# Memory loop: the update of w10 in two instructions, and z0 split at the same place

### What is the reference?

```python
q = l2norm(x @ Wq)
def step(carry, x_t):                      # 16 steps, one per row of the image
    params, mom = carry                    # params: ((w1_0, w2_0), (w1_1, w2_1)) for each of 8 images
    k = l2norm(x_t @ Wk);  v = x_t @ Wv
    lr, forget, eta = gates of x_t         # one number each per image
    g = grad(mean((mlp(params, k) - v) ** 2))
    new_mom = eta * mom - lr * g
    new_params = params * (1 - forget) + new_mom
# mlp: for w1, w2 in params:  h = h + gelu(h @ w1) @ w2
out = mlp(mean over images of the last params, q)
```

### Which lines change?

`updated_w10` issues two instructions in place of one: the first for pairs 0 and 1, the second for pairs 2 and 3, each with 256 columns and each with its own signal. So `w10_new` counts two per step, and everyone who waits for it waits for doubled counts. TensorE waits for the first of the two, issues the four matmuls of pairs 0 and 1, waits for the second, and issues the four of pairs 2 and 3. GpSimd and the code behind the loop wait for both.

```diff
@@ GpSimd, start
-            pool.tensor_copy(by_pair(w10), par("w1_0").unsqueeze(1).broadcast_to([P, J, E1])).then_inc(sem("w10_new"), 1)
+            pool.tensor_copy(by_pair(w10), par("w1_0").unsqueeze(1).broadcast_to([P, J, E1])).then_inc(sem("w10_new"), 2)
@@ GpSimd, loop
-                kept_channels(q10, w10, "w10_new", t + 1)
+                kept_channels(q10, w10, "w10_new", 2 * t + 2)
@@ VectorE, updated_w10
-                dve.tensor_tensor(by_pair(w10), momentum(3), by_pair(q10), ALU.add).then_inc(sem("w10_new"), 1)
+                for pairs in (slice(0, 2), slice(2, J)):
+                    dve.tensor_tensor(by_pair(w10)[:, pairs], momentum(3, pairs), by_pair(q10)[:, pairs], ALU.add).then_inc(sem("w10_new"), 1)
@@ TensorE, loop
-                def by_halves(bank, col, w, x):
-                    for j in range(J):
+                def by_halves(bank, col, w, x, pairs=range(J)):
+                    for j in pairs:
                         for h in range(2):
 ...
@@
-                pe.wait_ge(sem("w10_new"), t + 1)
-                by_halves(4, 0, w10, k_now).then_inc(sem("z0_done"), 1)
+                pe.wait_ge(sem("w10_new"), 2 * t + 1)
+                by_halves(4, 0, w10, k_now, range(0, 2))
+                pe.wait_ge(sem("w10_new"), 2 * t + 2)
+                by_halves(4, 0, w10, k_now, range(2, J)).then_inc(sem("z0_done"), 1)
@@ TensorE, behind the loop
-            pe.wait_ge(sem("w10_new"), NS + 1)
+            pe.wait_ge(sem("w10_new"), 2 * NS + 2)
```

### What did one profiled run look like?

One profiled execution on the slowest core, in us unless ns is written; L12 is line 12 of the kernel. 1 busy time (PEld: TensorE's weight loads), 2 busy tenths in 40 slices (PEclk: granted clock), 3 DMA queues, 4 the chain that ended last, 5 costly groups with the idle time before them and its releaser, 6 DMA issues.

```text
span 314.9 us, 8701 instructions
## 1 busy us (share of the span) xinstructions
PE 279.6 (89%) x3340; PEld 187.3 (59%) x3347; DVE 221.4 (70%) x440; ACT 145.2 (46%) x354; POOL 151.8 (48%) x255
## 2 busy tenths in 40 slices
PE   8798799999999999999999999979886776899982
PEld 3234557777777777777787777743333563446642
DVE  0826666767676776767767676773778699889995
ACT  2004666554564546654565545614130842178511
POOL 9400047778877787778877787730000166200000
PEclk9999999999999999999999999999999978999998
DMA  7000000000000000000000000000000000000001
GB/s 269 40 0 2 0 1 2 0 0 0 0 0 0 0 0 0 0 0 0 0 0 0 0 0 0 0 4 0 0 2 0 0 2 0 1 2 0 0 2 67
DMA packets 875, 3.11 MB, mean 10 GB/s; under 512 B 96, under 2 KB 96, under 8 KB 864
## 3 DMA queue, kind: packets, MB, share of 16 engines
q1 hardware_dynamic: 864, 2.96, 2.6%
HBM read 2.44 MB, written 0.52 MB: 9 GB/s over the span
## 4 chain that ended last, share of the span: by engine, by line
PE 68%; DVE 23%; ACT 4%; issue 4%; POOL 1%; DVEq 0%; POOLq 0%; ACTq 0%
PE ps L1128 16%; PE ps L1110 9%; PE ps L1119 9%; PE ps L1138 6%; DVE arena_mem L766 4%; PE ps L1315 3%; PE ps L1346 2%; PE ps L988 2%; DVE arena_att L850 2%; PE ps L1194 2%; PE ps L1013 2%; PE ps L1239 2%; DVE uf L870 2%; PE ps L1354 1%; ACT act_u L474 1%
## 5 line engine op out<-in xcount | busy, mean ns | idle before, releaser
L988 PE MATMUL ps<-zero 128*128 128x512 bf16 x133 | 35.0, 408 | 4.6 <-DVE uf L870 2.7
L342 POOL TENSOR_TENSOR arena_mem<-arena_mem,keep_e 128x512 f32<-128x512 f32 x32 | 34.3, 1073 | 0.0
L351 POOL TENSOR_TENSOR arena_mem<-arena_mem,keep_d 128x512 f32<-128x512 f32 x32 | 33.2, 1039 | 0.0
L759 DVE TENSOR_TENSOR arena_mem<-ps,arena_mem 128x512 f32<-128x512 f32 x49 | 32.0, 681 | 0.0
L484 ACT ACTIVATE arena_mem<-ps 128x512 f32<-128x512 f32 x48 | 28.7, 597 | 7.1 <-PE ps L1128 5.0
L1128 PE MATMUL ps<-const_sb,arena_mem 128*128 128x128 f32 x192 | 31.5, 287 | 0.0
L988 PEld LDWEIGHTS ps<-zero 128*128 128x128 bf16 x139 | 13.5, 104 | 23.8 <-issue 8.2
L474 ACT ACTIVATE act_u<-ps 128x128 f32<-128x128 f32 x32 | 8.9, 278 | 34.9 <-PE ps L1110 34.9
L1119 PE MATMUL ps<-act_u,arena_mem 128*64 128x16 f32 x512 | 20.6, 211 | 2.3
L1119 PEld LDWEIGHTS ps<-act_u,arena_mem 128*64 128x64 f32 x512 | 18.0, 137 | 7.7 <-issue 6.6
L777 DVE TENSOR_TENSOR ps<-ps,eta_d 128x512 f32<-128x512 f32 x32 | 22.1, 691 | 0.0
(11 more groups left out here) (269 smaller groups left out, 646.5 us busy)
## 6 DMA issues: line engine op xcount, KB each, us to landing
param_sb<-param SPq DMA_DIRECT2D x1, 840.5 KB, 8.2
arena_conv<-band SPq DMA_DIRECT2D x1, 576.0 KB, 6.5
xs_sb<-xs SPq DMA_DIRECT2D x1, 512.0 KB, 3.4
out<-xh SPq DMA_DIRECT2D x2, 256.0 KB, 2.1
const_sb<-const SPq DMA_DIRECT2D x1, 449.5 KB, 4.0
```

Of the source, the lines that this page charges most:

```text
L342: pool.tensor_tensor(qe[:, m, :].rearrange("p (b d) -> p b d", b=8), we[:, m, :].rearrange("p (b d) -> p b d", b=8), keep_e[:, bass.ts(t, ...
L351: pool.tensor_tensor(by_pair(kept), by_pair(w), keep_d[:, bass.ts(t, J)].unsqueeze(2).broadcast_to([P, J, E1]), ALU.mult).then_inc(sem("ke ...
L759: dve.tensor_tensor(by_pair(w11 if m == 1 else we[:, m, :]), momentum(m), by_pair(qe[:, m, :]), ALU.add)\
L988: pe.matmul(ps[:, bank, :], zero_bf[:, 0:P], zero_bf[:, :], start=True, stop=True)
```

### How fast was the old version?

| | us |
|---|---|
| median of the three runs | 319.49 |
| the profiled execution | 316.7 |
| its span, first to last instruction | 314.9 |
| PE busy | 279.6 |
| DVE busy | 221.4 |
| POOL busy | 151.8 |
| ACT busy | 145.2 |

### What did the forecast say?

The prediction took a step to be one long chain through TensorE, including w10's update and z0. 15 steps of 0.16 us less, 0.08 us more once, made 2.3 us less: 319.49 to 317.2 us, range 315.3 to 320.0.

### What happened to the run time?

The edit saved 0.61% of the run time.

The changed kernel takes 316.31 us (median of 10 runs, 315.19 to 317.36), the kernel before, timed beside it, 319.11 us (median of 10 runs). The ratio is 0.9939, with an interval of 0.9917 to 0.996: between 1.3 and 2.6 us less, 1.9 us as the best value. The two medians differ by more, 2.8 us: they take in an execution of the kernel before in a slower state (323.37 us), which the ratio leaves out. The forecast was 2.3 us less and a time of 317.2 us. It is a small gain, well under 2%, but clear of no change.

What follows compares the result with a forecast made beforehand.

Steps and rivals of the forecast that it cites:

- The bound: Memory loop: each step is one long chain through TensorE; update of w10 to end of z0 takes 1.41 us.
- VectorE's two instructions: Update of w10 on VectorE: the two halves overlap and take 0.77 us together, the second ready 0.08 us later than before.
- Rival (a): Update halves on VectorE don't overlap: the pair takes 0.85 us, 1.0 us less in all, 318.5 us; chance 0.14.
- z0's first half: First four z0 matmuls on TensorE: start after the fill, issued before the second half's release, so hidden altogether.
- z0's second half: Last four z0 matmuls on TensorE: released 0.06 us after the update's second half, then take 0.42 us.
- Rival (c): Half of z0 on TensorE costs only half, 0.33 us: 3.7 us less in all, 315.8 us; chance 0.13.
- The register instructions: Added on TensorE for the doubled counts, before z0's first wait and between its halves: taken to cost nothing.
- Behind z0: Work after z0 follows 0.16 us earlier; updates of w20 and w11 keep some 0.3 us margin, GpSimd can follow.
- The sum: Whole kernel: 15 x 0.16 = 2.4 us less, 0.08 us more behind the loop, so 2.3 us less.

Runs made afterwards that it cites:

- the update split alone: The change with z0 whole again, waiting for both halves of the update: ratio 1.0064 to the kernel before, step 0.064 us longer.
- one pair and three: The change with the cut after one pair instead of two, in the update and in z0: ratio 0.9979 to the kernel before, step 0.053 us shorter.
- z0 split alone: The change with the update as one instruction that counts two, TensorE's z0 still in halves: ratio 1.0021 to the kernel before, step 0.056 us longer.
- the last kernel: The change plus w10's gradient signalled in halves and the cut carried through gelu into the second layer: 311.83 us, ratio 0.9805 to the kernel before.

### Why was the prediction right, point by point?

- **The bound.** Right: the chain from update to z0 sets the step. Where an experiment changed this stretch alone, the step moved with it, within the rounding: -0.18 (1.23 against 1.41) and -0.169 in the change, +0.06 and +0.064 with the update split alone, -0.06 and -0.053 with one pair and three. In the others the stretch keeps the length of before (z0 split alone) or of the change, and the step moved by what lies outside it: 0.056 and 0.033 us in front of the update, w20's update behind z0, and the way from z0 to the second layer.
- **VectorE's two instructions.** Right: 0.77 us predicted from other rows, 0.76 measured, in 420 ns each. Rival (a), 0.85, is out. The Trainium skill ("VectorE: DVE Perf Modes", on the TRN2 errata) advises tiles of 512 elements or more, since a fixed part is paid per instruction; the traces agree that it is paid (0.07 us more for the pair), but 0.08 us of it runs beside the next instruction, and z0's split (0.233 us a step) is worth three times what the pair costs.
- **z0's first half.** It started 0.50 us after the update, 0.48 predicted. It is hidden, as said. The step of the sum that was off is the fill: taken at 0.21 us from its start, it holds z0 for 0.31, and so z0's first half starts when the fill lets it and not when the signal comes. It cost nothing here, as the prediction's other value for the fill (0.38 us, to the end of its record) had allowed for: the first half only has to be issued before the second signal. In the last kernel the same 0.10 us more per fill is what holds the second layer.
- **z0's second half.** Right in mechanism and nearly in size: 0.06 + 0.41 us behind the second half of the update, 0.42 predicted. Rival (c), 0.33, is out: the tail of the last record is paid whether eight or sixteen stand before it.
- **The register instructions.** Taken at nothing, and nothing they are on TensorE, with a gap between z0's halves and without one.
- **Behind z0.** No engine held the step, as said; w20's margin of some 0.3 us was 0.28 to 0.30. One point was wrong without consequence. GpSimd did not follow: its first factor (L358) starts 2.18 us after the update, 2.09 before, and 0.31 us after its own last product, where the prediction let it follow or be caught by the next wait. It was caught there, and the idle time in front of the next square fell from 0.95 to 0.7 us.
- **The sum.** 15 x 0.16 = 2.4 us predicted for the loop, 15 x 0.169 = 2.54 measured. The two runs of the change gave 0.9939 and 0.9933, 1.9 and 2.1 us. The time itself, 317.2 predicted and 316.31 measured, says less: it was counted from a median of three runs, and the profiled execution took 315.72 us, not the 314.4 forecast, because of the clock in front of the loop. Two side remarks of the prediction were wrong: that only about 2% can be told from no change (0.6% could), and 3.1 us in all from 0.22 a step under (c), where 15 x 0.22 - 0.08 is 3.2.

GpSimd's line, and its new releaser, in the timeline of the changed kernel, against the earlier trace rows:

```profile
137.09 0.29 POOL L385 TENSOR_TENSOR hf<-qraw,q_inv  x1 [0.20 <-POOL q_inv L382]
...
137.69 0.30 POOL L358 TENSOR_SCALAR z_e<-z_sq 128x128 f32<-128x128 f32 x1 [0.31 <-issue]
```

"issue" in place of the square: the square is done at 137.24, before GpSimd's last product ends at 137.38. GpSimd itself is the limit there now; what fills its 0.31 us between the two was not examined.

### What carries over to other kernels?

Where a producer and a consumer of equal length wait for each other on a loop's chain, a cut in two hides one half of each, and costs the fixed part that the producer's second instruction can't overlap (0.07 us here) and the tail of the consumer. Cost it as "end of the second part, plus release, plus the consumer's second part with its full tail", and move the cut to see that nothing else decides. One cut is worth little; the same cut carried on through the next engine gave more than the first, because it hid a tail and a hop between engines as well, until TensorE's own queue, with the fill between z0 and the second layer, became the bound. w20's update would let the second layer go only 0.07 us earlier, so it is the next in line. Whether a shorter fill would bring those 0.07 us was not tested.

### What did the runs show of the hardware that I had not expected?

- VectorE's update with a count of two started 0.06 us later after its releaser than the same update with a count of one (0.87 against 0.82 us idle): the wait for `g10` had moved from the addition into an instruction of its own in front of it.
- One fill of 512 columns held the small matmuls behind it for 0.31 to 0.32 us from its start, where fills in a row start every 0.21 us; z0's start in one pair and three and the second layer's in the last kernel show it.
- A signal put on the fourth-last matmul pair of a stream, four records before the end, came only 0.03 us before the one at the end (1.20 against 1.23 us after the stream's start).
- The granted clock in front of the loop differed between executions whose front part is the same (mean of 1.00 and 0.83 in the window from 14 to 24 us, behind a pause of TensorE of some 2 us in both), which moved the loop's start by 1.5 us. Distances within the loop repeat to 0.001 us per step (9.880 and 9.879), and told apart what the totals could not.
